# Projecting the next head's queries and keys inside the attention steps

**Profiler page.** One profiled execution on the slowest core, in us unless ns is written; L12 is line 12 of the kernel. 1 busy time (PEld: TensorE's weight loads), 2 busy tenths in 40 slices (PEclk: granted clock), 3 DMA queues, 4 the chain that ended last, 5 costly groups with the idle time before them and its releaser, 6 DMA issues.

```text
span 3353.7 us, 69306 instructions
## 1 busy us (share of the span) xinstructions
PE 3117.8 (93%) x27742; PEld 1888.2 (56%) x27742; DVE 2344.4 (70%) x3728; ACT 1447.4 (43%) x1719; POOL 1777.0 (53%) x838
## 2 busy tenths in 40 slices
PE   6999799989997999999989999999899988999995
PEld 3566466656664666556655666566556654454454
DVE  6788678758875888578867885788678862444454
ACT  3444444544454445344454445454544431222240
POOL 0687378737873877257756784677467851000000
PEclk9999899999998999999999999999999999999997
DMA  2000000000000000000000000000000012000002
GB/s 113 1 1 1 1 1 1 1 1 1 1 1 1 1 1 1 1 1 1 1 1 1 1 1 1 1 1 1 1 1 1 1 32 34 2 2 11 1 1 101
DMA packets 6621, 27.86 MB, mean 8 GB/s; under 512 B 864, under 2 KB 2272, under 8 KB 4320
## 3 DMA queue, kind: packets, MB, share of 16 engines
q1 hardware_dynamic: 6368, 24.00, 2.4%
HBM read 15.61 MB, written 8.39 MB: 7 GB/s over the span
## 4 chain that ended last, share of the span: by engine, by line
PE 82%; DVE 8%; issue 5%; ACT 3%; POOL 2%; DMA 0%; SPq 0%; ACTq 0%; POOLq 0%; DVEq 0%
PE st L1490 24%; PE pvo L1500 24%; PE mx L1471 13%; DVE arena L879 3%; PE st L1436 2%; PE st L1590 2%; PE st L1609 2%; PE st L1518 2%; PE mx L1590 2%; PE st L1677 2%; PE pvo L1454 2%; DVE arena L868 1%; PE mx L1754 1%; POOL arena L562 1%; PE mx L1715 1%
## 5 line engine op out<-in xcount | busy, mean ns | idle before, releaser
L879 DVE TENSOR_REDUCE arena<-mx 128x1 f32<-128x512 f32 x2048 | 1348.3, 685 | 318.6 <-PE mx L1471 306.1
L562 POOL TENSOR_TENSOR arena<-arena 128x1024 f32<-128x1024 f32 x640 | 1515.3, 2368 | 56.1 <-ACT arena L629 9.0
L629 ACT ACTIVATE arena<-st 128x1024 f32<-128x1024 f32 x1024 | 1049.0, 1024 | 1147.2 <-PE st L1490 1082.8
L1500 PE MATMUL pvo<-arena 128*64 128x256 f32 x8192 | 1094.8, 382 | 34.6 <-DVE arena L846 21.3
L1490 PE MATMUL st<-arena 128*64 128x512 bf16 x8192 | 1098.8, 383 | 5.4 <-ACT arena L612 5.4
L1500 PEld LDWEIGHTS pvo<-arena 128*64 128x64 f32 x8192 | 658.6, 138 | 274.4 <-ACT arena L629 27.2
L1471 PE MATMUL mx<-arena 128*64 128x512 bf16 x4096 | 740.1, 386 | 49.8 <-DVE arena L879 43.8
L1490 PEld LDWEIGHTS st<-arena 128*64 128x64 bf16 x8192 | 545.5, 111 | 309.9 <-issue 11.4
L558 POOL TENSOR_TENSOR arena<-arena 128x1024 f32<-128x1024 f32 x64 | 150.9, 2358 | 904.2 <-ACT arena L629 904.2
L1471 PEld LDWEIGHTS mx<-arena 128*64 128x64 bf16 x4096 | 238.4, 109 | 379.1 <-DVE arena L879 235.6
L899 DVE TENSOR_TENSOR arena<-arena 128x1024 f32<-128x1024 f32 x64 | 101.2, 1581 | 163.5 <-ACT arena L629 163.5
(11 more groups left out here) (251 smaller groups left out, 2023.5 us busy)
## 6 DMA issues: line engine op xcount, KB each, us to landing
X<-in_x SPq DMA_DIRECT2D x8, 1024.0 KB, 12.7
out<-X SPq DMA_DIRECT2D x8, 1024.0 KB, 9.2
arena<-in_rel_table SPq DMA_DIRECT2D x8, 364.5 KB, 17.4
arena<-in_w_qkv_t SPq DMA_DIRECT2D x1, 768.0 KB, 11.9
arena<-in_w_t SPq DMA_DIRECT2D x2, 288.0 KB, 4.1
arena<-in_w_t SPq DMA_DIRECT2D x1, 384.0 KB, 3.4
arena<-in_w_t SPq DMA_DIRECT2D x2, 192.0 KB, 4.3
arena<-in_w_proj_t SPq DMA_DIRECT2D x1, 256.0 KB, 12.1
```

The lines of the kernel that those rows point to most:

```text
L562: pool.tensor_tensor(acc_pool[:, :, :], acc_pool[:, :, :], prob[:, j % NBUF, :, :], ALU.add).then_inc(pool_sums, 1)
L629: act.activation(prob[:, j % NBUF, :, :], st[j % 2][:, :, :], ACT.Exp, scale=SCALE0).then_inc(exp_done, 1)
L879: dve.tensor_reduce(part_max[:, u % SUBS, u // SUBS:u // SUBS + 1], mx[u % 2][:, :], AX.X, ALU.max).then_inc(mx_free, 1)
L1500: last = pe.matmul(pvo[half * DH:(half + 1) * DH, 0:QB], v_sb[:, 2 * j + c, h * DH:(h + 1) * DH], prob[:, j % NBUF, c, half * QB:(half + 1 ...
```

**Starting point.**

| | before |
|---|---|
| time, median of 3 runs | 3354.93 us (3353.78 to 3354.95) |
| profiled execution: time / span | 3355.45 us / 3353.7 us |
| TensorE matmul busy | 3117.8 us (93%) |
| TensorE weight loads busy | 1888.2 us (56%) |
| VectorE busy | 2344.4 us (70%) |
| GpSimd busy | 1777.0 us (53%) |
| ScalarE busy | 1447.4 us (43%) |
| chain that ended last | TensorE 82%, VectorE 8%, issue 5%, ScalarE 3%, GpSimd 2% |
| mean granted TensorE clock | 0.968 |

**Reference program.**

```python
xn = ((xg - mu) * jax.lax.rsqrt(var + EPS)).reshape(b, c, t)
xn = xn * gn_scale[None, :, None] + gn_bias[None, :, None]
qkv = jnp.einsum('oc,bct->bot', w_qkv, xn) + b_qkv[None, :, None]
...
q, k, v = jnp.split(qkv_h, 3, axis=1)
w = jnp.einsum('bct,bcs->bts', q * scale, k * scale)
w = jax.nn.softmax(w.astype(jnp.float32), axis=-1).astype(qkv.dtype)
a = jnp.einsum('bts,bcs->bct', w, v).reshape(b, c, t)
h = jnp.einsum('oc,bct->bot', w_proj, a) + b_proj[None, :, None]
return (xf + h).reshape(b, c, *spatial)
```

**Patch.** Blocks of the next head's queries and keys are projected inside the steps of the present head, one block in each step: TensorE in slot 6 (into `misc`, as two column halves), ScalarE's high parts in slots 7 and 8, VectorE's low parts in slot 8. The key tiles hold two heads, the query tiles are a ring of nine blocks, and the eighth step of a head makes the maxima of the next head's first step. Only the first head keeps the preparation stage. Values of heads 2, 4 and 6 are made in a stage of their own, into the four `st` banks. Statistics and group norm of the second image move from the eighth step of the fourth head into slots of steps from the first to the third head, one statistic a step; the statistics of the next layer move likewise. The steps of ScalarE and VectorE are written out, where six of eight were a loop.

```diff
-UNITS_IN_SLOT = (0, 2, 3, 2, 2, 2, 3, 3, 3, 3, 3, 3, 3, 0, 0, 0)
+UNITS_IN_SLOT = ((0, 2, 3, 2, 2, 2, 3, 3, 3, 3, 3, 3, 3, 0, 0, 0),
+                 (0, 2, 3, 2, 2, 2, 5, 3, 2, 2, 3, 3, 3, 0, 0, 0))
...
+RING = NTB + 1
+PROJ_SLOT, HI_SLOTS, LO_SLOT = 6, (7, 8), 8
...
-        q_hh = early([P, HW], BF16)
-        k_hl = early([P, HW], BF16)
-        q_lm = early([P, HW], BF16)
-        k_h1 = early([P, HW], BF16)
+        q_hh = early([P, RING * TB], BF16)
+        k_hl = early([P, 2, HW], BF16)
+        q_lm = early([P, RING * TB], BF16)
+        k_h1 = early([P, 2, HW], BF16)
...
+        def makes_next(hh):
+            return hh + 1 < HEADS
+        def values_first(hh):
+            return hh > 0 and hh % V_HEADS == 0
...
+        def slots(hh, tb):
+            return [[] for _ in range(NPAIR)] if last_step(hh, tb) else SLOTS[makes_next(hh)]
...
+                def high_parts(hh, i, src):
                     q, k = slice(0, DH), slice(DH, P)
+                    n = hh * NTB + i
+                    act.wait_ge(qk_ready, n + 1)
+                    for dst, half in ((q_hh[q, q_block(n)], q), (k_hl[k, hh % 2, i * TB:(i + 1) * TB], k)):
+                        act.activation(dst, src[half, :], ACT.Identity,
+                                       bias=b_qk[half, hh // NH, hh % NH:hh % NH + 1]).then_inc(hi_done, 1)
+                def high_copies(hh, i):
+                    q, k = slice(0, DH), slice(DH, P)
+                    n, cols = hh * NTB + i, slice(i * TB, (i + 1) * TB)
+                    act.wait_ge(hi_done, n * PARTS + 2)
+                    for dst, src in ((q_hh[k, q_block(n)], q_hh[q, q_block(n)]),
+                                     (k_h1[k, hh % 2, cols], k_hl[k, hh % 2, cols])):
                         act.activation(dst, src, ACT.Copy).then_inc(hi_done, 1)
...
+                def values(hh):
+                    if hh % NH:
+                        copy_out(hh * NTB - 1)
+                    for i in range(NTB):
+                        copy_values(hh, i, bank[i % PROJ_BANKS])
...
+                        if makes_next(hh) and j == HI_SLOTS[0]:
+                            high_parts(hh + 1, tb, misc[:, :])
+                        if makes_next(hh) and j == HI_SLOTS[1]:
+                            high_copies(hh + 1, tb)
...
+                def low_parts(hh, i, src):
                     q, k = slice(0, DH), slice(DH, P)
+                    n, cols = hh * NTB + i, slice(i * TB, (i + 1) * TB)
+                    dve.wait_ge(hi_done, n * PARTS + 2)
+                    for dst, half, hi in ((q_lm[k, q_block(n)], q, q_hh[q, q_block(n)]),
+                                          (k_hl[q, hh % 2, cols], k, k_hl[k, hh % 2, cols])):
+                        dve.scalar_tensor_tensor(dst, src[half, :], b_qk[half, hh // NH, hh % NH:hh % NH + 1], hi,
+                                                 ALU.add, ALU.subtract).then_inc(lo_done, 1)
...
                     for j in range(NPAIR):
-                        if turn:
-                            for u in SLOTS[j]:
-                                unit_max(g + 1, u)
+                        for u in slots(hh, tb)[j]:
+                            unit_max(g + 1, u)
...
+                        if makes_next(hh) and j == LO_SLOT:
+                            low_parts(hh + 1, tb, misc[:, :])
+                        next_stats(hh, tb, j)
...
+                def values(hh):
+                    n = hh // V_HEADS * NTB
+                    if hh % NH:
+                        weighted_values(hh * NTB - 1, NPAIR - 1)
+                    else:
+                        pe.wait_ge(y_added, hh // NH * N_PROJ)
+                    pe.wait_ge(pair_w_ready, hh // V_HEADS + 1)
+                    for i in range(NTB):
+                        if i >= PROJ_BANKS:
+                            pe.wait_ge(v_copied, n + i + 1 - PROJ_BANKS)
+                        make_values(hh, i, bank[i % PROJ_BANKS])
+                def next_parts(hh, tb, k):
+                    if k == 0:
+                        pe.wait_ge(head_w_ready, hh + 1)
+                        pe.wait_ge(o_norm_ready, ((hh - 1) * NTB + tb) * 2 + 2)
+                    for half in range(2):
+                        cols = slice(half * DH, (half + 1) * DH)
+                        last = pe.matmul(misc[cols, :], w_head[:, k, cols], X[:, hh // NH, k, tb * TB:(tb + 1) * TB],
+                                         start=(k == 0), stop=(k == KT - 1))
+                    if k == KT - 1:
+                        last.then_inc(qk_ready, 1)
...
+                        if makes_next(hh) and j == PROJ_SLOT:
+                            next_parts(hh + 1, tb, 0)
+                            units = take(1)
+                            next_parts(hh + 1, tb, 1)
+                        take(len(units))
...
+                prepare_first()
+                for hh in range(HEADS):
+                    if values_first(hh):
+                        values(hh)
+                    for tb in range(NTB):
+                        step(hh, tb)
+                    if hh % NH == NH - 1:
+                        outputs(hh // NH)
```

More of the change, by code:

```diff
@@ L39, with unit_slots @@
 UNITS = SUBS * NTB
-UNITS_IN_SLOT = (0, 2, 3, 2, 2, 2, 3, 3, 3, 3, 3, 3, 3, 0, 0, 0)
-def unit_slots():
+UNITS_IN_SLOT = ((0, 2, 3, 2, 2, 2, 3, 3, 3, 3, 3, 3, 3, 0, 0, 0),
+                 (0, 2, 3, 2, 2, 2, 5, 3, 2, 2, 3, 3, 3, 0, 0, 0))
+def unit_slots(counts):
     slots, u = [], 0
-    for n in UNITS_IN_SLOT:
+    for n in counts:
         slots.append(list(range(u, u + n)))
         u += n
+    assert u == UNITS
     return slots
-SLOTS = unit_slots()
-LAST_UNIT_SLOT = max(j for j in range(NPAIR) if SLOTS[j])
-assert SLOTS[LAST_UNIT_SLOT][-1] == UNITS - 1 and LAST_UNIT_SLOT + 2 < NPAIR
+SLOTS = [unit_slots(counts) for counts in UNITS_IN_SLOT]
+LAST_UNIT_SLOT = 12
+assert all(s[LAST_UNIT_SLOT] and not any(s[LAST_UNIT_SLOT + 1:]) for s in SLOTS)
 TURN_SLOT = LAST_UNIT_SLOT + 2
 assert TURN_SLOT <= NPAIR - 2
+HEADS = B * NH
+RING = NTB + 1
+PROJ_SLOT, HI_SLOTS, LO_SLOT = 6, (7, 8), 8
 SUM_SLOT, INV_SLOTS, NORM_SLOT = 2, (3, 4), 5
@@ L66 @@
 CONSTS = 6
-PE_NORM_SLOTS = (9, 11, 13, 15)
-ACT_NORM_SLOT = 12
-DVE_NORM_SLOTS = (8, 10, 12, 14, 15)
+NORM_HEAD = 2
+MEANS_SLOT, NORM_PE_SLOT, NORM_SD_SLOT = 9, 11, 12
+STATS_SLOT = 10
 X_PIECES = 2
@@ L197, in build @@
         gn = early([P, 8, KT])
-        b_qk = early([P, NH])
+        b_qk = early([P, B, NH])
         b_v = early([P, KT])
@@ L412, in build, with q_block, follows_outputs, last_step @@
         stored = sem("stored")
+        def q_block(g, first=0, n=TB):
+            at = g % RING * TB + first
+            return slice(at, at + n)
+        def makes_next(hh):
+            return hh + 1 < HEADS
+        def values_first(hh):
+            return hh > 0 and hh % V_HEADS == 0
+        def follows_outputs(hh, tb):
+            return hh % NH == 0 and tb == 0
+        def last_step(hh, tb):
+            return hh == HEADS - 1 and tb == NTB - 1
+        def slots(hh, tb):
+            return [[] for _ in range(NPAIR)] if last_step(hh, tb) else SLOTS[makes_next(hh)]
         def exps(g, j):
@@ L599, in prepare, with prepare_first @@
+                def prepare_first():
+                    act.wait_ge(bv_ready, 1)
                     for i in range(NTB + V_LAG):
                         if i < NTB:
[L601 to L607, removed]
@@ L619, in copy_out, with step @@
                     act.activation(o_raw[:, :], pvo[:, 0:QB], ACT.Copy).then_inc(o_copied, 1)
-                def step(g, tb, tail, turn, norm=False):
+                def step(hh, tb):
+                    g = hh * NTB + tb
                     for j in range(NPAIR):
@@ L640, in group_sd @@
                     act.activation(gn[:, 3, :], misc[:, 4:4 + KT], ACT.Sqrt, bias=eps[:, 0:1]).then_inc(sd_ready, 1)
[L642 to L647, removed]
                 act.wait_ge(consts_ready, CONSTS)
@@ L651, in attention_layer @@
                 group_sd(0)
[L652 to L657, removed]
+                prepare_first()
+                max_row(0)
+                for hh in range(HEADS):
[4 more added lines that the diff above has]
+                    if hh % NH == NH - 1:
+                        copy_out((hh + 1) * NTB - 1)
             def later_layers():
@@ L859, in prepare, with prepare_first @@
+                def prepare_first():
+                    head_weights(0)
+                    value_weights(0)
                     for i in range(NTB + LAG):
-                        units = range((i - LAG) * SUBS, (i - LAG + 1) * SUBS) if i >= LAG else ()
-                        for u in units:
-                            unit_max(hh * NTB, u)
+                        for u in range((i - LAG) * SUBS, (i - LAG + 1) * SUBS) if i >= LAG else ():
+                            unit_max(0, u)
                         if i < NTB:
[L865 to L875, removed]
```

(188 more changed lines are left out.)

122 lines of the change are left out of this document (50 added, 72 removed).

**Estimate beforehand.** TensorE was taken to bound the attention, without gaps inside a step but alternating with other engines between heads. Terms: -347 (stages) + 101 (projection) + 63 (values) + 11 (stalls) = -172 us, so 3183 us, between 3155 and 3225.

**Outcome.** Run time went down by 3.6%.

| | before | changed |
|---|---|---|
| median time | 3354.94 us | 3233.78 us (3232.53 to 3235.02) |
| ratio, 95% interval | | 0.964 (0.9623 to 0.9656) |
| span of the profiled execution | 3353.7 us | 3233.3 us |
| mean granted TensorE clock | 0.968 | 0.985 |

The kernel is 121 us faster; 172 were forecast. The windows of the changed kernel, with the columns of the earlier trace rows: a step without a statistic, a step with one, and the stage of values with the step behind it.

What follows compares the result with a forecast made beforehand.

Steps and rivals of the forecast that it cites:

- The stages between heads: At head changes: seven preparation stages go, four of 47.5 us and three of 52.2 us, together 347 us; value stages add 63.
- The values of one head change: Three stages of values, each eight blocks of two groups at 1.16 us, 18.6 us, plus some 2.5 us to drain and refill.
- The eighth step: Last step of a head: takes up 32 units of maxima in today's time, being already as long as a full step.
- The projection: One block in each of 56 steps, eight instructions in column halves: about 1.8 us instead of 1.98, 101 us in all.
- The waits inside the steps: VectorE gets about 2 us more per step, which fits in 37 us; 0.2 us of stalls each allowed, 11 us.
- The forecast's strongest case against itself: In-order queues lock together around the projection; 56 steps each grow by 6 us: +52 us, 3407 us; chance of slower 0.03.

**Why the direction was right and the gain too large.**

**Where the gain comes from.** The kernel is 121 us faster because 32 reductions of VectorE for each head change, 22.2 us of work, now run inside the eighth step of a head, which had none and was nearly as long as the others. With the projection left inside the steps and only these maxima put back between the heads, the kernel took 3378.6 us in one run, 145 us more than the changed one and 23 us more than the one before. So the projection, moved in this form, gains nothing by itself; it pays by making the next head's queries and keys early enough for the maxima to move. That run still held the waits inside the steps that are told below; some 52 us of them go with a better order (49 steps at 0.76 us, 28 at 0.52), so by this estimate the projection alone could have gained some 29 us, which no run shows. The preparation stage that went was for its longer part paced by VectorE, which worked through reductions and low parts (from 392.4 to 413.2 us without a break) while TensorE waited for it. The timeline before, a row of TensorE and four of VectorE:

```profile
384.85 0.41 PE L1471 MATMUL mx<-arena 128*64 128x512 bf16 x2 [2.37 <-DVE arena L879]
...
396.54 1.53 DVE L868 SCALAR_TENSOR_TENSOR arena<-st,arena 64x512 bf16<-64x512 f32 x2
398.10 2.54 DVE L879 TENSOR_REDUCE arena<-mx 128x1 f32<-128x512 f32 x4
400.68 1.53 DVE L868 SCALAR_TENSOR_TENSOR arena<-st,arena 64x512 bf16<-64x512 f32 x2
402.24 2.54 DVE L879 TENSOR_REDUCE arena<-mx 128x1 f32<-128x512 f32 x4
```

**The stages between heads (forecast: 347 us go, 63 come back for values).** Right, and somewhat low: net 304 us against 284. The values of one head change were forecast at 21 us and took 15.2. The estimate had added busy times of short groups, 1.16 us for eight instructions; in one run of 128 instructions TensorE needed 14.56 us, 0.91 for eight.

**The eighth step (forecast: it takes the 32 units of maxima, with one reduction of VectorE each, in the time that it had).** Right. With the units and the projection it takes 37.91 or 38.43 us, as the other steps of a head do. With the units taken out again it was 7 us shorter, about TensorE's own 0.22 us for each unit, so VectorE's 22 us lay beside other work there. The forecast took the step's old length as given and did not say what set it. The timeline before shows it: GpSimd's sums followed each other without a break, and the last exponentials of the step waited for them, so TensorE had time to spare (a row of GpSimd and one of ScalarE):

```profile
343.01 25.16 POOL L562 TENSOR_TENSOR arena<-arena 128x1024 f32<-128x1024 f32 x10
...
362.56 1.02 ACT L629 ACTIVATE arena<-st 128x1024 f32<-128x1024 f32 x1 [1.41 <-POOL arena L562]
```

**The projection (forecast: about 1.8 us a step).** Right: its column halves run side by side, 0.86 us for each of the two parts, 1.73 us a block, 97 us in all.

**The waits inside the steps (forecast: VectorE's 2 us more fit in, 0.2 us of stalls each, 11 us).** This step failed: they cost 72 us. It was right that VectorE has room, 30.45 us of 37.91; it was wrong to conclude from that sum that TensorE would hardly wait. What counts is the spacing of the units of maxima, since only two buffers stand between the engines and a unit takes TensorE 0.22 us but VectorE 0.65. The cost has three parts:

- 0.75 us in 56 steps: behind the projection stand two units of slot 6 and the first of slot 7 in a row, after VectorE had idled 1.25 us during it. With the statistic moved (next item) the kernel took 3213.8 us; with one unit put ahead of the projection as well, the steps fell from 37.91 to 37.15 us and the kernel took 3174.7. The work on each engine was the same.
- 0.52 us in 32 steps: a statistic of 0.69 us in slot 10, where three units a slot leave VectorE 0.39 us of 2.37. Moved behind the last unit, it cost nothing (38.43 to 37.91 us).
- 0.24 us in 56 steps: the low parts. With 504 of 512 of their columns left out a step went from 37.91 to 37.67 us; this is near the 0.2 us of stalls that the forecast had allowed.

The Trainium skill, page "PSUM — Partial Sum Buffer", section "Engine vs sequencer instructions", says that VectorE's queue is strictly first in, first out and that matmuls start in program order. The trace agrees for the matmuls: during a wait of 0.84 us for a buffer of maxima, the scores of slot 7, which need none, stood behind the blocked unit.

**The start (not in the forecast).** 9 us: the rows of ones in the doubled key tile are two fills of one partition, 6.88 us each instead of 3.47, a fill of zeros takes 3.47 instead of 1.76, and they stand on VectorE ahead of the first statistics, which began at 25.4 instead of 16.4 us. The change doubles the key tiles, and the forecast gave the filling of them no time.

Waits (+61 us) and start (+9) over the forecast, stages (-20, of which the group norm gives 10 back) and projection (-4) under it, and small terms make about the 51 us by which the time lay above the forecast 3183. The forecast's strongest case against itself was that TensorE waits for a buffer of maxima around the projection and each step grows by 6 us, the projection's 1.8 included. That mechanism came, at a smaller size: the steps grew by 2.6 to 3.1 us, and the waits in them were 1.0 to 1.5 us where the 6 us left 4.2.

**What to carry to other kernels.**

Ask of a stage which engine sets its pace before moving work out of it: here the matmuls that moved were not what it mainly waited for, and most of the gain lay in the reductions that could follow them. When work is put into a loop that streams without gaps, the sum of an engine's busy time does not tell whether it fits: count, slot by slot, how many hand-overs come in a row and how many buffers stand between. A long instruction of the producer belongs between hand-overs, not ahead of a bunch of them, and extra work of the consumer where none are due.

**What the runs showed of the hardware.**

- A fill of one partition costs by its length: 3.47 us for 4096 and 6.88 us for 8192 bf16 elements, while 64 partitions x 4096 elements of uint32 took 3.47 us too. The Trainium skill, page "VectorE: DVE Perf Modes", section "Zero memsets can be issued as uint32 (trn2)", states one cycle per element whatever the type; these rows agree in that the time doubles with the elements and is the same for both types. The zeros of the key tile were written as uint32 here, the rows of ones were not.
- TensorE's busy share hides short waits: of 0.84 us lost behind two units the profile counts 0.57 as idle, since the row of the two units reads 0.69 us where the next instruction can start 0.43 us after them. Over a step 0.99 us were lost where busy time left 0.63 open.
- With the maxima in a stage of their own, TensorE waiting on VectorE between units, its granted clock was 0.61 over 25 us (levels of 1.2 and 2.4 GHz mixed), and 0.95 in the step behind it, against 1.00 in the step ahead.
